# Graph layers on one core: how each node's picks are placed, and when the masks are cleared

**Trace summary.** The page is one execution under the profiler, slowest core; times in us unless marked ns, Lnnn a source line. Parts: engine busy times, 40 slices in busy tenths (PEclk is TensorE's granted clock), DMA queues, the critical chain, the costliest instruction groups (busy, mean ns, idle before and its releaser), DMA issues. The chain is left out here.

```text
span 4970.1 us, 48372 instructions
## 1 busy us (share of the span) xinstructions
PE 3739.1 (75%) x16011; PEld 1589.9 (32%) x16011; DVE 3885.0 (78%) x5124; ACT 943.7 (19%) x2780; POOL 3103.7 (62%) x3043
## 2 busy tenths in 40 slices
PE   1801068766766399999976989798987898969897
PEld 0401022222222134444432434333433343424343
DVE  4698488877877567777757888798887988878887
ACT  0100010000000198888841000010001000010000
POOL 5200377777777534444435777777776777767777
PEclk9999579988888799999988999899998999989998
DMA  9995365544545399999965444444444444444443
GB/s 361 397 402 233 87 201 168 169 144 145 172 139 154 98 211 206 208 208 209 207 138 157 135 140 136 118 141 132 140 130 126 137 133 133 132 134 135 140 137 95
DMA packets 359755, 843.42 MB, mean 170 GB/s; under 512 B 97017, under 2 KB 174559, under 8 KB 359327
## 3 DMA queue, kind: packets, MB, share of 16 engines
q0 software_dynamic: 137488, 313.46, 29.3%
q1 hardware_dynamic: 172624, 436.91, 24.9%
q10 hardware_dynamic: 49392, 89.94, 5.7%
HBM read 597.79 MB, written 242.28 MB: 169 GB/s over the span
## 5 line engine op out<-in xcount | busy, mean ns | idle before, releaser
L2429 PE MATMUL c_wide<-c_choice,c_parts 128*128 128x512 fp8e4 x8232 | 1881.7, 387 | 283.1 <-DVE c_odd L2514 136.9
L2303 POOL DMA_INDIRECT c_ring<-table,near x1288 | 1293.6, 1004 | 445.7 <-issue 327.9
L2429 PEld LDWEIGHTS c_wide<-c_choice,c_parts 128*128 128x128 bf16 x8232 | 797.8, 99 | 1337.2 <-DVE c_odd L2514 195.8
L2514 DVE TENSOR_TENSOR c_odd<-c_odd,c_wide 128x1024 f32<-128x1024 f32 x644 | 783.5, 1217 | 55.5 <-PE c_wide L2429 52.7
L2514 DVE TENSOR_TENSOR c_even<-c_even,c_wide 128x1024 f32<-128x1024 f32 x672 | 817.5, 1217 | 8.1 <-PE c_wide L2429 1.9
L1529 PE MATMUL a_wide<-a_choice,a_parts 128*128 128x512 fp8e4 x2058 | 526.6, 402 | 181.9 <-DVE a_hidden L1612 168.8
L1924 ACT ACTIVATE b_mass<-b_onehot,mask_r 128x128 f32<-128x128 bf16 x2058 | 607.2, 387 | 100.2 <-DVE b_onehot L2004 73.9
L1983 PE MATMUL b_agg<-b_mass,b_h_row 128*128 128x512 f32 (+1 forms) x1372 | 561.0, 558 | 74.1 <-DMA b_mass<-masks 74.0
L1894 POOL DMA_DIRECT2D b_mass<-masks x343 | 299.6, 962 | 475.5 <-ACT b_mass L1924 359.7
L1612 DVE TENSOR_TENSOR a_hidden<-a_wide,a_minus_bt 128x1024 f32<-128x1024 f32 x343 | 417.1, 1216 | 132.4 <-PE a_wide L1529 132.1
L1414 POOL DMA_INDIRECT masks<-a_value,a_cell x379 | 428.1, 1130 | 115.5 <-issue 114.6
(11 more groups left out here) (352 smaller groups left out, 2992.5 us busy)
## 6 DMA issues: line engine op xcount, KB each, us to landing
c_choice<-chosen SPq DMA_DIRECT2D x196, 896.0 KB
masks<-n_zeros SPq DMA_DIRECT2D x196, 784.0 KB, 8.0
b_mass<-masks POOLq DMA_DIRECT2D x343, 448.0 KB, 11.6
a_pick_row<-picks ACTq DMA_DIRECT2D x343, 256.0 KB
chosen<-a_choice SPq DMA_DIRECT2D x49, 896.0 KB, 5.4
c_ring<-table,near POOLq DMA_INDIRECT x1288
c_source<-table SPq DMA_DIRECT2D x28, 448.0 KB, 6.0
c_own_rows<-own_xh SPq DMA_DIRECT2D x14, 448.0 KB, 6.0
```

What stands on the lines that cost most here:

```text
L2303: pool.indirect_dma_start(ring[:, at + j, :], None, table1[layer % 2], bass.IndirectOffsetOnAxis(of_u[:, j:j + 1], 0)).then_inc(landed[n % ...
L2429: last = pe.matmul(wide[q][:, lo_c:hi_c], parts[:, s, part, :], choice[e][:, s % CHUNK, lo_c:hi_c], start=(part == 0), stop=(part == 2))
L2514: dve.tensor_tensor(side[:, :], side[:, :], found, ALU.max).then_inc(taken, 1)
```

**Starting point.**

| | us |
|---|---|
| median of 3 runs | 4972.48 |
| lowest, highest | 4972.26, 4973.69 |
| the profiled execution | 4971.88 |
| its span, first to last instruction | 4970.1 |
| DVE busy | 3885.0 (78%) |
| PE busy | 3739.1 (75%) |
| POOL busy | 3103.7 (62%) |
| ACT busy | 943.7 (19%) |

**Task.**

```python
h = relu(layernorm(x))
# layer 0, row = src, col = dst
hid  = relu(h[row] @ W1[:d] + h[col] @ W1[d:] + b1)
mask = sigmoid(hid @ W2 + b2)
w    = mask / (segment_sum(mask, row) + 1e-9)
agg  = segment_sum(w * h[col], row)
x = x + relu(where(deg > 0, 0.5*h + 0.5*agg, h) @ Wl + bl)
# layer 1, four times
h = relu(layernorm(x))
h = relu(segment_max(h[src], dst) @ W + b + h @ R)
x = x + h
```

**Patch.** It does two things. In the lists block the 49 searches go. The second sort becomes a full one, descending, with the codes inverted by XOR with `LEFT_KEY`; the first neighbour of each tile is marked by a key below all others (`part_firsts`), so the one sort brings the rest to the front and the firsts to the back. There, `place_firsts` adds to each key what is missing from its place, and six passes with steps of 32, 16, 8, 4, 2 and 1 places move each first by those bits of its distance that are set, by an XOR into `stepped` and a minimum with the shifted copy. The count is done by halving additions. On SyncE the last 58 clears leave the lists block: 34 are issued at the start of the rank block and 24 at the start of the picks block, at whose end all are waited for.

```diff
+FIRST_KEY, LEFT_KEY = P * (BLOCK - 1), 3 * (NO_CODE + 1) - 1
 CLEARS, EARLY_CLEARS, CLEARS_AHEAD = 4 * TILES, 8, 4
 FIRST_CLEARS, CLEARS_BETWEEN = 60, 10
+CLEARS_IN_RANK = 34
+FIRST_IN_RANK = EARLY_CLEARS + FIRST_CLEARS + PASSES * CLEARS_BETWEEN
+FIRST_IN_PICKS = FIRST_IN_RANK + CLEARS_IN_RANK
...
+        def clear_some(sp, first, count):
+            for n in range(first, first + count):
+                sp.wait_ge(cells_cleared[n % CLEARS_AHEAD], n // CLEARS_AHEAD * 16)
+                clear_cells(sp, n)
+            return first + count
...
-            seen = [sb(f"n_seen{m}", [P, TILES, BLOCK >> m], I16) for m in range(4)]
-            least = sb("n_least", [P, TILES, TILES], I16)
-            lo_up = sb("n_lo_up", [P, TILES, TILES])
+            place_up = sb("n_place_up", [P, BLOCK], I16)
+            lo_up = sb("n_lo_up", [P, TILES, LANES], I16)
+            stepped = sb("n_stepped", [P, BLOCK + BLOCK // 2, LANES], I16)
...
-                clear_some(done, CLEARS - done)
+                assert done == FIRST_IN_RANK
                 sp.wait_ge(stored, 4 * 16)
                 for e in range(2):
                     sp.wait_ge(ab_stored[e], (PASSES + 1 - e) // 2 * 16)
-                for e in range(CLEARS_AHEAD):
-                    sp.wait_ge(cells_cleared[e], CLEARS // CLEARS_AHEAD * 16)
...
-                def pick(s):
-                    if s:
-                        listed.wait()
-                    listed.did(dve.tensor_scalar(seen[0][:, :, :], code[:, :, :], s * P, None, ALU.bitwise_xor))
-                    for m in range(3):
-                        width = BLOCK >> (m + 1)
-                        listed.wait()
-                        listed.did(dve.tensor_tensor(seen[m + 1][:, :, :], seen[m][:, :, 0:width],
-                                                     seen[m][:, :, width:2 * width], ALU.min))
-                    listed.wait()
-                    listed.did(dve.tensor_reduce(least[:, s, :], seen[3][:, :, :], AX.X, ALU.min))
-
-                def note_picks():
-                    own.did(dve.tensor_scalar(lo_up[:, :, :], least[:, :, :], -1.0, float(P), ALU.mult, ALU.add))
-                    own.wait()
-                    own.did(dve.tensor_scalar(record[:, :, PICK_AT:OWN_B_AT].rearrange("p t s -> p s t"),
-                                              lo_up[:, :, :], 0.0, None, ALU.max))
-
-                def compare(src, dst, length, gap, first, both=True):
-
+                def compare(src, dst, length, gap, down):
+
+                    first, last = (ALU.max, ALU.min) if down else (ALU.min, ALU.max)
                     listed.wait()
                     if length == BLOCK:
-                        a, b = [src[:, 0:first, :].rearrange("p (m w j) t -> p m w (j t)", w=2, j=gap)[:, :, w, :]
+                        a, b = [src[:, :, :].rearrange("p (m w j) t -> p m w (j t)", w=2, j=gap)[:, :, w, :]
                                 for w in range(2)]
-                        lo, hi = [dst[:, 0:first, :].rearrange("p (m w j) t -> p m w (j t)", w=2, j=gap)[:, :, w, :]
+                        lo, hi = [dst[:, :, :].rearrange("p (m w j) t -> p m w (j t)", w=2, j=gap)[:, :, w, :]
                                   for w in range(2)]
-                        listed.did(dve.tensor_tensor(lo, a, b, ALU.min))
-                        if both:
-                            listed.did(dve.tensor_tensor(hi, a, b, ALU.max))
+                        listed.did(dve.tensor_tensor(lo, a, b, first))
+                        listed.did(dve.tensor_tensor(hi, a, b, last))
                         return
                     for d in range(2):
                         a, b = [src[:, :, :].rearrange("p (b d m w j) t -> p b d m w (j t)", d=2, m=length // (2 * gap), w=2,
                                                        j=gap)[:, :, d, :, w, :] for w in range(2)]
                         lo, hi = [dst[:, :, :].rearrange("p (b d m w j) t -> p b d m w (j t)", d=2, m=length // (2 * gap),
                                                          w=2, j=gap)[:, :, d, :, w, :] for w in range(2)]
-                        listed.did(dve.tensor_tensor(lo, a, b, ALU.max if d else ALU.min))
-                        listed.did(dve.tensor_tensor(hi, a, b, ALU.min if d else ALU.max))
-
-                def sort_codes(at, first):
+                        listed.did(dve.tensor_tensor(lo, a, b, last if d else first))
+                        listed.did(dve.tensor_tensor(hi, a, b, first if d else last))
+
+                def sort_codes(at, down=False):
 
                     length = 2
                     while length <= BLOCK:
                         gap = length // 2
                         while gap:
-                            src, dst = sorted_by[at], sorted_by[1 - at]
-                            if length < BLOCK:
-                                compare(src, dst, length, gap, BLOCK)
-                            elif gap == BLOCK // 2:
-                                compare(src, dst, length, gap, BLOCK, both=first == BLOCK)
-                            else:
-                                compare(src, dst, length, gap, first)
+                            compare(sorted_by[at], sorted_by[1 - at], length, gap, down)
                             at, gap = 1 - at, gap // 2
                         length *= 2
                     return at
 
-                def drop_first_of_tile(at):
+                def part_firsts(at):
 
                     keys, apart = sorted_by[at], sorted_by[1 - at]
                     listed.wait()
                     listed.did(dve.tensor_tensor(apart[:, 1:BLOCK, :], keys[:, 1:BLOCK, :], keys[:, 0:BLOCK - 1, :],
                                                  ALU.bitwise_xor))
                     listed.wait()
-                    listed.did(dve.tensor_scalar(apart[:, 1:BLOCK, :], apart[:, 1:BLOCK, :], float(P), float(EMPTY_CODE),
-                                                 ALU.is_ge, ALU.mult))
-                    listed.did(dve.memset(apart[:, 0:1, :], EMPTY_CODE))
+                    listed.did(dve.tensor_scalar(apart[:, 1:BLOCK, :], apart[:, 1:BLOCK, :], float(P),
+                                                 float(LEFT_KEY ^ FIRST_KEY), ALU.is_ge, ALU.mult))
+                    listed.did(dve.memset(apart[:, 0:1, :], LEFT_KEY ^ FIRST_KEY))
+                    listed.did(dve.tensor_scalar(keys[:, :, :], keys[:, :, :], LEFT_KEY, None, ALU.bitwise_xor))
                     listed.wait()
-                    listed.did(dve.tensor_tensor(apart[:, :, :], apart[:, :, :], keys[:, :, :], ALU.max))
+                    listed.did(dve.tensor_tensor(apart[:, :, :], apart[:, :, :], keys[:, :, :], ALU.bitwise_xor))
                     return 1 - at
 
                 def count_left(at):
 
+                    part, width = stepped[:, 0:BLOCK, :], BLOCK // 2
                     listed.wait()
-                    listed.did(dve.tensor_scalar(seen[0][:, :, :].rearrange("p t n -> p n t"), sorted_by[at][:, :, 0:TILES],
-                                                 float(EMPTY_CODE), None, ALU.is_lt))
+                    listed.did(dve.tensor_scalar(part, sorted_by[at][:, :, :], float(LEFT_KEY ^ EMPTY_CODE), None, ALU.is_gt))
+                    while width:
+                        listed.wait()
+                        listed.did(dve.tensor_tensor(part[:, 0:width, :], part[:, 0:width, :], part[:, width:2 * width, :],
+                                                     ALU.add))
+                        width //= 2
                     listed.wait()
-                    listed.did(dve.tensor_reduce(load[:, :], seen[0][:, :, :], AX.X, ALU.add))
+                    listed.did(dve.tensor_copy(load[:, :], part[:, 0, 0:TILES]))
 
                 def list_left(at):
                     src, dst = sorted_by[at], sorted_by[1 - at]
                     listed.wait()
-                    listed.did(dve.tensor_scalar(dst[:, 0:NEAR, :], src[:, 0:NEAR, :], P - 1, None, ALU.bitwise_xor))
+                    listed.did(dve.tensor_scalar(dst[:, 0:NEAR, :], src[:, 0:NEAR, :], LEFT_KEY ^ (P - 1), None,
+                                                 ALU.bitwise_xor))
                     listed.wait()
                     listed.did(dve.tensor_scalar(record[:, :, INFO:INFO + NEAR].rearrange("p t n -> p n t"),
                                                  dst[:, 0:NEAR, 0:TILES], float(ZERO_ROW), None, ALU.min))
+
+                def place_firsts(at):
+
+                    keys = sorted_by[at]
                     listed.wait()
-
+                    listed.did(dve.tensor_tensor(keys[:, :, :], keys[:, :, :],
+                                                 bc(place_up[:, :].unsqueeze(2), [P, BLOCK, LANES]), ALU.add))
+                    listed.did(dve.memset(stepped[:, BLOCK:BLOCK + BLOCK // 2, :], LEFT_KEY))
+                    step = BLOCK // 2
+                    while step:
+                        listed.wait()
```

(32 more changed lines are left out.)

**Estimate beforehand.** VectorE was taken to end the lists stage, SyncE's clears 25 us behind. Lists -139.8, rank +8 and picks +7 sum to -124.8 us, giving 4848 us from 4971.88 profiled, range 4832 to 4866.

**After the run.** Change in run time: -2.5%.

The changed kernel takes 4851.19 us (median of 4 runs, 4842.25 to 4851.71) against 4972.37 for the kernel before; the ratio is 0.9753, 95% interval 0.9737 to 0.977. Forecast were 4848 and the range 4832 to 4866. In the profiled executions the span falls from 4970.1 to 4849.9, 120.2 us, where the forecast said 124.8.

A forecast was written before the change was run, and what follows sets the result against it.

The forecast's parts named there:

- What bounds the kernel: Lists stage: VectorE sets its end, SyncE's clears 25 us behind; VectorE savings beyond that need the clears moved.
- Part 1: Lists stage, VectorE: the new work takes 80.6 us in place of 239.6, done at 311 (308 to 325).
- Part 2: End of the lists stage: the h_t store landing at 330 ends it, some 19 us behind VectorE; gain 139.8 us.
- Part 3: Rank stage: 34 clears added beside scatters and loads cost +8 us, bounds 0 and +14.
- rival 4: Rank stage: scatters wait for each other in the software queue, +330 us, 5178, slower than before; chance 0.02.
- the two rules: Rank stage: engines serve queues packet by packet (+8), or increments wait for the engine's earlier writes across queues (+13).
- Part 4: Picks stage: 24 clears make it 52 us plus, against 45.1 of VectorE: +7, bounds +3 and +10.
- Rival 1: Rank and picks stages: the moved clears hide wholly, costing 0 and +3 us, total 4836; chance 0.14.
- rival 2: Rank stage: contention costs more than addition, scatter and load times grow by half, +20 us, 4868; chance 0.12.
- rival 3: Lists stage: VectorE stays last, int16 sort and shifts at 1.06 ns per element, ending at 361, total 4879; chance 0.03.
- The signs of being wrong: VectorE busy at 331, rank stage over 115 or under 101 us, scatters further apart, or a difference behind the picks stage.
- Rival 5: Stages behind the picks stage fall otherwise by starting 125 us earlier: 15 us either way, 4833 or 4863; chance 0.05.

The follow-up runs named there:

- e1: Changed kernel with the new placing kept, but all 58 late clears put back in the lists stage: 4942.38 us, ratio 0.9928 to the kernel before.
- e2: Kernel before, old searches kept, with only the clears moved (34 to the rank stage, 24 to the picks stage): 4993.51 us, ratio 1.0042.
- e7: Changed kernel with 28 more VectorE passes over 3200 int16 elements before the picks are noted: 4867.25 us.
- f1: The changed kernel as it is, timed again beside the version with 32 late clears on one chip: 4854.15 us, ratio 0.9749 to the kernel before.
- e5: Changed kernel with the rank stage's 34 clears issued in the lists stage instead: 4895.3 us.
- e4: Changed kernel with the picks stage's 24 clears issued in the lists stage instead: 4877.43 us.
- e6: Changed kernel with the clears split 24 in the rank stage and 34 in the picks stage: 4870.66 us.

**Why the prediction was right.**

- *The total* owes something to luck. By stages the errors are -4.1 (lists), +5.2 (rank), +0.7 (picks) and +2.9 (behind); the first two nearly cancel, and that is chance.
- *What bounds the kernel* held, and e1 and e2 show it from both sides. "Beyond 25 us worth nothing" came out as 29.8 in e1, whose h_t store left 3.9 us earlier than in the kernel before.
- *Part 1*, VectorE: sum 80.6, measured 81.0. Parting 5.6 for 5.8, second sort 42.55 for 42.6, counting 4.05 for 4.0, list 2.5, placing 22.5 for 22.0, noting 3.7 for 3.7. The broadcast add took 3.49 for 3.4, at the rate of the broadcast XOR; the halving adds 2.77 in all; the int16 source made the strided record write 2.83, as the list's row said. The large uncertainty (1.8 or 3.4, 2.9 or 5.4) was settled by taking the row whose operand layout or source type was the same.
- *Part 2*: h_t ends the lists stage. By SyncE's wait of 13.5 us it landed at 325.9, 14.2 us behind VectorE (forecast 19; e7 finds 14.3). The stage was 4.1 better than forecast because SyncE reached h_t at 311.25, not 315.01. "SyncE up to 315.01 is the same" is a step that failed, in the kernel's favour; why is open (see the last section).
- *Part 3* was mis-sized: +13.2 for +8, within the bounds. Of the 13.2, 8.1 stand ahead of the first load, which left 89.5 us into the stage (81.4 before; forecast 81 to 88, so this sign failed), and 5.1 in the loads behind it (24.0 us for 18.9). "30 of 34 done" at 84 us was too early: SyncE issued the 34th clear, for which the 30th must be down, only at 89.5. (84 less 23 is also 61 us for the clears, not 59.) DMA times add, and somewhat more than add: 67.1 + 23.2 + 16.0 with latency made 109, measured is 113.5. The nearest reason in the rows is the rate: with the scatters running, 372 GB/s at a share of 1.01, less the scatters' 136 of before, leaves 236 GB/s or 18.2 clears of 784 KB in 62 us; a share of 0.63 at 407 GB/s would have been 19.8. That is 3 us; f1, with 358 GB/s there, has the longer rank stage. Taking +8 rather than the additive +9 gave room to an overlap that wasn't there. The scatters land in 8.2 us instead of 2.7, as the bound of Part 3 had it. POOL's pace, 345.2 to 406.1 for 49, is unchanged, which excludes rival 4 as forecast. What makes them land late, packets served in turn or the increment held back by other queues' writes, the two rules cited from the Trainium skill (DMA: Bandwidth & Descriptors, Queues, rings and completion order), wasn't told apart. POOL's unchanged pace agrees with the first, and the stage's +13.2 is the price that the second was given; but in the changed kernel the first load went out right behind SyncE's 34th clear (416.66 and 416.71), so it doesn't show when the last record had landed, and no run changes one rule without the other.
- *Part 4*: 54.95 for 54.3. The picks store left 40.7 us into the stage (forecast 41), and SyncE waited for it and for clears 9.9 us past VectorE's handover.
- *Rival 1* falls by e2 and e5, *rival 2* is 5 us of its 20 (the loads' pieces go down to the 16 bytes of row_info, not to 128), *rival 3* by the rows of the second sort.
- *The signs of being wrong*: the changed kernel's rank stage stays under the 115 us named there, f1's (115.35) does not. So the mechanism of the rank stage repeats, but its size stands at the edge of what was allowed.
- *Rival 5*, that the stages behind fall otherwise, is the one I held too small. The same code behind the picks stage took 4338.3 (e4) to 4366.8 us (e6), and f1's five runs differ by 24. The result itself has only +2.9 us there. With "10 us, from no change" I had also taken three runs of one chip for the spread; the kernel before ran from 4964.65 to 4987.17 over all its runs.

**What to carry to other kernels.**

When one engine ends a stage, ask at once who ends it next and by how much: here the placing alone was worth 30 us and the move alone -21, together 121. Work that only has to be done by some later point belongs where its resource is idle, and each stage's room is what its own chain leaves: once 34 and 24 clears had filled two stages, the next 38 us came from moving 32 clears, from these two and from the lists stage, to a stage with a DMA share of 0.55. Transfers that a barrier doesn't wait for flow on across it: in e5 four of them gave back 7 us, because the stage behind had DMA time to spare; in e4, where it had none, it grew by 4.4.

**Not expected of the hardware.**

- In the changed kernel the seven passes of ten clears and a store take less: from the first table_a store to the h_t store 164.33 to 311.25, 146.9 us, against 150.65. All kernels with the new placing have the h_t store at 311.1 to 311.8 (those with ten clears a pass), both with the old search at 315.0 and 315.6. The lead grows from 186 us on, ahead of VectorE's first changed instruction at 226. e2, the kernel before with the clears moved, lacks the lead, so it goes with the new placing and not with the move. Where the buffers lie in SBUF is one difference that remains; it wasn't tried alone, so the cause is open.
- The stages behind the picks stage vary by up to 28 us between executions of the same code, e4 being quickest there at the lowest mean granted clock of all, 0.885 against 0.906 to 0.913. The mean clock doesn't tell these times, and what does stays open.
